# Four layer-norm scalings of the gate input z: from VectorE, in one block, to ScalarE, one after each of four half-scans

## The chip, the cores and the metric

The kernel runs on 8 cores of one Trainium2 chip as one launch. The time is the device time of the slowest core, in microseconds (us). Each core computes one half of the 512 tokens of one of four sequences, so the cores do the same work on different data and don't wait for each other.

## The reference

For each token x (512 channels) and its context (256 channels), a selective state-space layer (Mamba) and a mixture of experts follow each other, each behind a tanh gate:

```python
x = x + tanh(g_xattn) * ssm(ctx, z=layernorm(x))
x = x + tanh(g_ffn) * moe(layernorm(x))      # 8 experts, top 2, and a shared one

# ssm, per channel e (512) and state n (16):
delta = softplus(dt_proj @ dt_lo + dt_b)
state = state * exp(delta * A) + delta * u * B[n]
y     = sum_n state * C[n] + D * u
y     = y * silu(z)                          # z = (x - mean) * rstd
```

What matters here is `z`: the two operands of the layer norm, mean and 1/sqrt(var + eps), are per channel row in the layout used (128 partitions x 4 chunks, normalised over 512 elements), and the kernel needs z and its sigmoid for the first 256 columns of each of the 4 chunks.

## The kernel before

There is no scheduler. Each engine has a list of steps, written out by a Python generator (`order_on_dve`, `order_on_act`, `order_on_pool`, `order_on_pe`), and runs it strictly in that order. Semaphores carry the dependences. An instruction that waits holds up everything behind it on its engine.

The 512 channels are 4 chunks of 128. For the 256 tokens before its own, a core needs only the state at their end. That is the lead: 32 units (8 for each chunk). Unit i is a TensorE product (`arg`, L1209), an exponential on ScalarE (`exp_unit`, L804), a product on VectorE (`multiply_unit`, L968) and, for each two units, a sum over tokens on TensorE (`sum_lead`, L1225). Three PSUM banks are used in turn, so `arg` of unit i waits for the product of unit i-3. After the 8 units of chunk c, ScalarE copies the sums out of PSUM (`evacuate_lead_sum`, step "sums" c, L796), TensorE lays them out (`pick_states`, "pick" c, L1238), and VectorE makes from them the first states (`start_states`, "start" c, L977, tile h0). GpSimd adds these to the inputs of the scan (`inject`, L692).

The own 256 tokens are scanned in 16 blocks, each of two half-scans of 128x512 (`scan_half`, L988). The decays of a half are two exponentials on ScalarE (`exp_decay`, L825), made three halves ahead. GpSimd makes the inputs of a block (`outer`, L675) and multiplies the states by C (`weigh`, L699), TensorE sums over states (`sum_blocks`, L1263), VectorE gates (`gate`, L1004, L1008). On VectorE the list alternates: half-scan k, product of unit 11 + k, and "start" 1 stands between the product of unit 17 and half-scan 7. ScalarE's list follows VectorE's: at the product of unit k it makes the exponential of unit k + 3, at half-scan k the decays of half k + 3, and "sums" 1 stands at the product of unit 15, ahead of the exponential of unit 18.

Of z: VectorE makes mean and variance (`z_mv`), GpSimd raises the variance to -1/2 (`scale_z` of GpSimd, L637 and L639, tile z_rstd), VectorE scales the four chunks (`scale_z` of VectorE, L938, subtract and multiply with two operands per partition), in one block between the product of unit 9 and "start" 0. ScalarE then makes the sigmoid by exp, log and exp at half-scans 5, 8 and 10 (`Z_AFTER_HALF`), and GpSimd multiplies it by z (L652).

Of the kernel before, what the change touches and what calls it, by code (L numbers as in the profile page):

```python
# [5 lines left out]
ALU = mybir.AluOpType  # L6
ACT = mybir.ActivationFunctionType
# [4 lines left out]
P = 128  # L12
NB = 4
L = 512
HALF = L // 2
# [3 lines left out]
NW = DM // P  # L19
# [41 lines left out]
AFTER_GATE_ON_ACT = {0: ("scan", 22), 1: ("scan", 27), 2: ("scan", 30)}  # L61
EXPS_AHEAD, DECAYS_AHEAD = 3, 3
DECAYS_FROM = 4
Z_AFTER_HALF = {5: "exp_z", 8: "log_z", 10: "sigmoid_z"}
FOLD_FIRST_AT = 13
DU_ON_PE = {2: 3, 3: 5}
# [14 lines left out]
def order_on_dve():  # L81
    for c in range(NW):
        for k, step in enumerate(("delta", "suffix", "du", "keep")):
            yield step, c
            if (c, step) == (0, "suffix"):
                yield "mean", 0
            if c >= 1 and step == "keep":
                yield "clear", c - 1
            if c >= 2 or (c, step) == (1, "keep"):
                yield from (("multiply", i) for i in range(*(FIRST_MULTIPLIES[c, step])))  # L90
    yield from (("z", c) for c in range(NW))
    yield "start", 0
    yield from (("multiply", i) for i in range(START_AFTER, AHEAD))
    for j in range(N_BLOCKS):
        first, last = units_until(j), units_until(j + 1)
        middle = (first + last + 1) // 2
        yield "scan", HALVES * j
        if j in WEIGHED_ON_DVE:
            yield "weigh", HALVES * j
        yield from (("multiply", i) for i in range(first, middle))  # L100
        if HALVES * j in GATE_AT:
            yield "gate", GATE_AT[HALVES * j]
        if j % BLOCKS == BLOCKS - 1 and j + 1 < N_BLOCKS:
            yield "start", j // BLOCKS + 1
        yield "scan", HALVES * j + 1
        if j in WEIGHED_ON_DVE:
            yield "weigh", HALVES * j + 1
        yield from (("multiply", i) for i in range(middle, last))
        if HALVES * j + 1 in GATE_AT:
            yield "gate", GATE_AT[HALVES * j + 1]  # L110
    yield "gate", NW - 1


def order_on_act():

    decays = 0
    for c in range(2):
        yield "abs", c
        yield "exp_abs", c
        yield "log", c  # L120
    yield "abs", 2
    yield "exp_abs", 2
    yield "exp", 0
    yield "du", 0
    yield "log", 2
    yield "exp", 1
    yield "exp", 2
    yield "du", 1
    yield "abs", 3
    for what, k in order_on_dve():  # L130
        if what == "multiply":
            if k == 1:
                yield "exp_abs", 3
            if k == 2:
                yield "log", 3
            if k == DU_ON_ACT[2]:
                yield "du", 2
            if k == DU_ON_ACT[3]:
                yield "du", 3
            if k % UNITS == UNITS - 1 and k < len(LEADS) - 1 and SUMS_FIRST:  # L140
                yield "sums", k // UNITS
            if k + EXPS_AHEAD < len(LEADS):
                yield "exp", k + EXPS_AHEAD
            if k % UNITS == UNITS - 1 and k < len(LEADS) - 1 and not SUMS_FIRST:
                yield "sums", k // UNITS
            if k >= DECAYS_FROM and decays < DECAYS_AHEAD * S_HALF:
                yield "decay", decays
                decays += 1
                if decays == 2:
                    yield "first", 0  # L150
            if k == len(LEADS) - 1:
                yield "sums", NW - 1
        if what == ("weigh" if k // HALVES in WEIGHED_ON_DVE else "scan"):
            for h in (h for h in range(DECAYS_AHEAD, N_HALVES) if decay_before(h) == k):
                if (h + HALVES) % (BLOCKS * HALVES) == 0 and h + HALVES < N_HALVES:
                    yield "first", (h + HALVES) // (BLOCKS * HALVES)
                yield "decay", S_HALF * h
                yield "decay", S_HALF * h + 1
            if k >= ROWS_FROM and k - ROWS_FROM < NE:
                yield "row_sum", k - ROWS_FROM  # L160
        if what == "scan" and k in Z_AFTER_HALF:
            yield Z_AFTER_HALF[k], 0
        if what in ("scan", "weigh"):
            for c in (c for c, at in AFTER_GATE_ON_ACT.items() if at == (what, k)):
                yield "square", c
# [158 lines left out]
def mamba_moe_kernel(nc, xz, xT, ctxT, per_partition, in_wT, dt_wT, dt_b, down_w, down_rows, up_w, up_b, out):  # L324
    bc_dram = nc.dram_tensor("bc_scratch", (2 * NS, HALF), F32, kind="Internal").ap()

    with ExitStack() as ctx:
        def sb(name, shape, dt=F32):
            return ctx.enter_context(nc.sbuf_tensor(name, shape, dt))
# [78 lines left out]
        z = sb("z", [P, NW, L])  # L408
        z_stats = sb("z_stats", [P, NW, 6])
        z_mv = sb("z_mv", [P, NW, 2])  # L410
        z_rstd = sb("z_rstd", [P, NW])
        z_gate = sb("z_gate", [P, NW, HALF])
        down_rows_in = states[:, 0:BLOCKS].rearrange("p j w -> p (j w)").rearrange("p (e d) -> p e d", d=DM)
        shared_rows_in = z[:, TT]
# [90 lines left out]
        z_scaled = sem("z_scaled")  # L505
# [23 lines left out]
        z_scale = sem("z_scale")  # L529
# [73 lines left out]
        def _(pool):  # L603
# [30 lines left out]
            def scale_z():  # L634

                pool.wait_ge(z_step, NW + 1)
                nc.gpsimd.tensor_scalar(z_rstd[:], z_mv[:, :, 1], EPS, None, ALU.add).then_inc(z_scale, 1)  # L637
                pool.wait_ge(z_scale, 1)
                nc.gpsimd.tensor_tensor(z_rstd[:], z_rstd[:], minus_half.broadcast_to([P, NW]), ALU.pow).then_inc(z_scale, 1)  # L639

            def centre_x():

# [79 lines left out]
        def _(act):  # L722
# [45 lines left out]

            act.wait_ge(pool_consts, POOL_CONSTS)

            def exp_z():

                act.wait_ge(z_scaled, NW)
                nc.scalar.activation(z_gate[:], z[:, :, 0:HALF], ACT.Exp, scale=-1.0).then_inc(z_act, 1)
# [25 lines left out]
            def exp_unit(i):  # L800

                act.wait_ge(arg_done, i + 1)
                bank = ps[:, LEAD_BANKS[i % len(LEAD_BANKS)], :]
                nc.scalar.activation(bank, bank, ACT.Exp).then_inc(lead_exp, 1)  # L804
# [40 lines left out]
            for what, k in order_on_act():  # L845
                if what == "row_sum":
                    sum_rows(k)
                if what == "square":
                    square(k)
                if what == "abs":  # L850
                    abs_of(k)
                if what == "exp_abs":
                    exp_abs_of(k)
                if what == "log":
                    log_of(k)
                if what == "du":
                    evacuate_dut(k)
                if what == "exp":
                    exp_unit(k)
                if what == "exp_z":  # L860
                    exp_z()
                if what == "log_z":
                    log_z()
                if what == "sigmoid_z":
                    sigmoid_z()
                if what == "sums":
                    evacuate_lead_sum(k)
                if what == "first":
                    exp_first(k)
                if what == "decay":  # L870
                    exp_decay(k)
# [24 lines left out]
        def _(dve):  # L896
# [34 lines left out]
            def make_suffix(c):  # L931
                dve.wait_ge(delta_ready, c + 1)
                nc.vector.tensor_tensor_scan(suffix[:, c, 0:HALF - 1][:, ::-1], ones[:, 0:HALF - 1], ps[:, DT_BANKS[c], 1:HALF][:, ::-1],
                                             0.0, ALU.mult, ALU.add).then_inc(suffix_ready, 1)

            def scale_z(c):
                dve.wait_ge(z_scale, 2)
                nc.vector.tensor_scalar(z[:, c, 0:HALF], z[:, c, 0:HALF], z_mv[:, c, 0:1], z_rstd[:, c:c + 1], ALU.subtract, ALU.mult  # L938
                                        ).then_inc(z_scaled, 1)

            def keep_mean():
                dve.wait_ge(stat_done, 2)
# [68 lines left out]
            for what, k in order_on_dve():  # L1011
                if what == "delta":
                    make_delta(k)
                if what == "suffix":
                    make_suffix(k)
                if what == "du":
                    make_du(k)
                if what == "mean":
                    keep_mean()
                if what == "z":  # L1020
                    scale_z(k)
                if what == "keep":
                    keep_delta(k)
                if what == "multiply":
                    multiply_unit(k)
                if what == "clear":
                    clear_decay(k)
                if what == "start":
                    start_states(k)
                if what == "scan":  # L1030
                    scan_half(k)
                if what == "weigh":
                    weigh_half(k)
                if what == "gate":
                    gate(k)
# [438 lines left out]
```

## Time and profile before

| | us |
|---|---|
| median of 3 runs (141.12 to 141.37) | 141.37 |
| the profiled execution | 141.32 |
| span of its slowest core, from first to last instruction | 139.6 |
| spans of its eight cores | 139.0 to 139.6 |
| busy in that span: TensorE, VectorE, GpSimd, ScalarE | 124.4, 112.7, 100.5, 84.3 |

The granted TensorE clock is full (1.00) on all cores but one with 0.999. The span leaves out 1.7 us of the profiled time. In the rows an instruction is named by engine (PE is TensorE, DVE VectorE, ACT ScalarE, POOL GpSimd), line, output <- inputs. "x2" after a row's shapes means that two neighbouring instructions were merged. On ScalarE and VectorE neighbouring instructions overlap by some 0.1 us, so the step from one start to the next (the pitch) is shorter than the duration.

### The profile page before, as it was taken

Reading aid. Unit: us, or ns where it says so; the run is one execution under the profiler, and the core shown is the slowest. Engines: PE = TensorE matmul, PEld = TensorE weight load, DVE = VectorE, ACT = ScalarE, POOL = GpSimd, SP = SyncE. Lnnn points to the kernel's source line nnn. Section 1 sums busy time; section 2 is a strip of 40 time slices with the busy share of each in tenths; the row PEclk is TensorE's granted clock in tenths of the full one; section 3 lists DMA queues with packets and bytes.
Section 4 is the critical chain, followed back from the end, with each engine's and each line's share of the span. In section 5 each row is a group of like instructions: output and inputs, shape, how many; then the busy total and the mean of one; then the engine's idle time right before and its main releaser. Section 6 shows DMA issues by size and latency. Waiting matters only on the chain.

```text
span 139.6 us, 2220 instructions; the slowest of 8 cores (139.0 to 139.6 us)
## 1 busy us (share of the span) xinstructions
PE 124.4 (89%) x724; PEld 67.3 (48%) x724; DVE 112.7 (81%) x190; ACT 84.3 (60%) x177; POOL 100.5 (72%) x81
## 2 busy tenths in 40 slices
PE   6989968879989887985599999999999999999990
PEld 6635504424435223521245445785767788444430
DVE  6009992899999999999999999769990289989872
ACT  3119459988594879999773596469991145431000
POOL 5699977619995999799999999999980027630000
PEclk9999999999999999999999999999999999999999
DMA  3999700489997043898540595000000000000101
GB/s 126 175 291 296 285 3 9 150 129 205 338 274 208 25 89 73 221 272 321 154 80 0 160 343 180 1 0 0 0 5 0 0 2 0 5 0 0 75 0 75
DMA packets 5775, 15.94 MB, mean 114 GB/s; under 512 B 586, under 2 KB 1386, under 8 KB 5124
## 3 DMA queue, kind: packets, MB, share of 16 engines
q1 hardware_dynamic: 5764, 15.80, 40.5%
q8 instruction: 6, 0.10, 0.3%
q14 instruction: 5, 0.04, 0.1%
HBM read 11.05 MB, written 0.56 MB: 83 GB/s over the span
## 4 chain that ended last, share of the span: by engine, by line
PE 45%; DVE 32%; issue 10%; DMA 4%; ACT 4%; SPq 1%; DVEq 1%
PE ps L1343 12%; PE ps L1398 11%; PE ps L1263 8%; DVE lead L968 7%; DVE states L988 7%; DVE u L913 6%; DMA states<-in_ctxT 4%; PE ps L1209 4%; DVE ps L988 3%; DVE z L938 2%; PE ps L1225 2%; DVE states L994 2%; PE ps L1327 1%; PE ps L1401 1%; PE ps L1320 1%
## 5 line engine op out<-in xcount | busy, mean ns | idle before, releaser
L1209 PE MATMUL ps<-diag_a,suffix 128*128 128x512 f32 x64 | 33.6, 625 | 2.8 <-DVE lead L968 1.9
L675 POOL TENSOR_TENSOR states<-dd_own,b_own 128x1024 f32<-128x1024 f32 x12 | 28.1, 2366 | 4.3 <-DMA dd_own<-dd 4.3
L825 ACT ACTIVATE ps<-dd_own,per_p 128x255 f32<-128x255 f32 x64 | 27.9, 468 | 4.1 <-DVE states L988 2.8
L804 ACT ACTIVATE ps<-ps 128x512 f32<-128x512 f32 x32 | 18.6, 585 | 11.8 <-PE ps L1209 11.8
L988 DVE TENSOR_TENSOR_SCAN states<-ps,states 128x512 f32<-128x512 f32 x20 | 24.2, 1208 | 0.0
L699 POOL TENSOR_TENSOR states<-states,c_own 128x1024 f32<-128x1024 f32 x10 | 23.5, 2363 | 0.0
L968 DVE TENSOR_TENSOR lead<-ps,du_t 128x512 f32<-128x512 f32 x32 | 21.4, 671 | 0.3 <-ACT ps L804 0.2
L1343 PE MATMUL ps<-x,w_down 128*128 128x256 f32 x72 | 17.6, 388 | 0.3 <-issue 0.3
L1209 PEld LDWEIGHTS ps<-diag_a,suffix 128*128 128x128 f32 x64 | 10.1, 189 | 12.5 <-issue 11.4
L1398 PE MATMUL ps<-w_up,diag_a 128*128 128x512 f32 x36 | 15.9, 592 | 0.0
L655 POOL TENSOR_TENSOR diag_a<-ident,per_p 128x2048 f32<-128x2048 f32 x4 | 14.3, 3613 | 0.8 <-ACT per_p L727 0.8
L1343 PEld LDWEIGHTS ps<-x,w_down 128*128 128x128 f32 x72 | 13.0, 190 | 2.8 <-issue 1.3
L1225 PEld LDWEIGHTS ps<-lead,b_t 128*32 128x32 f32 x256 | 6.0, 108 | 16.2 <-DVE lead L968 13.2
L1225 PE MATMUL ps<-lead,b_t 128*32 128x128 f32 x256 | 10.3, 278 | 3.9 <-DVE lead L968 3.8
L1137 DVE SCALAR_TENSOR_TENSOR z<-ps,gated_share,z 128x512 f32<-128x512 f32 x16 | 12.0, 749 | 1.5
L913 DVE SCALAR_TENSOR_TENSOR u<-ps,per_p,u 128x511 f32<-128x511 f32 (+2 forms) x12 | 8.2, 744 | 5.6 <-ACT u L731 5.5
L1263 PE MATMUL ps<-states,fold 128*32 128x256 f32 x96 | 10.5, 381 | 0.1
L1398 PEld LDWEIGHTS ps<-w_up,diag_a 128*128 128x128 f32 x36 | 6.8, 190 | 7.7 <-issue 5.7
L675 POOL TENSOR_TENSOR diag_a<-dd_own,b_own 128x1024 f32<-128x1024 f32 x4 | 9.4, 2356 | 0.0
L719 POOL TENSOR_TENSOR diag_a<-diag_a,dd 128x256 f32<-128x256 f32 x9 | 6.3, 733 | 3.9 <-ACT dd L881 2.3
L988 DVE TENSOR_TENSOR_SCAN diag_a<-ps,diag_a 128x512 f32<-128x512 f32 x6 | 7.2, 1219 | 1.7 <-POOL diag_a L692 1.1
L1155 PE MATMUL ps<-states 128*128 128x512 f32 x16 | 8.1, 650 | 0.4 <-DMA states<-in_ctxT 0.4
(141 smaller groups left out, 182.4 us busy)
## 6 DMA issues: line engine op xcount, KB each, us to landing
dd_own<-dd SPq DMA_DIRECT2D x16, 256.0 KB, 5.2
w_down<-in_down_w SPq DMA_DIRECT2D x2, 1152.0 KB, 10.2
states<-in_down_rows SPq DMA_DIRECT2D x1, 2048.0 KB, 8.8
w_up<-in_up_w SPq DMA_DIRECT2D x1, 1280.0 KB
z<-in_xz SPq DMA_DIRECT2D x1, 1024.0 KB, 10.3
w_up<-in_up_w SPq DMA_DIRECT2D x1, 1024.0 KB
states<-in_in_wT SPq DMA_DIRECT2D x2, 256.0 KB, 3.7
states<-in_ctxT SPq DMA_DIRECT2D x2, 256.0 KB, 4.5
```

The lines of the kernel that those rows point to most:

```text
L675: nc.gpsimd.tensor_tensor(block_states(j).rearrange("p (s l) -> p s l", l=HALF), dd_own[:, j % DD_RING, 1, None, :].broadcast_to([P, OWN, ...
L699: nc.gpsimd.tensor_tensor(block_states(j), block_states(j), c_own[:], ALU.mult).then_inc(weighed_pool, 1)
L804: nc.scalar.activation(bank, bank, ACT.Exp).then_inc(lead_exp, 1)
L825: nc.scalar.activation(decay_bank(h)[:, k * HALF + 1:(k + 1) * HALF], dd_own[:, j % DD_RING, 0, 1:HALF], ACT.Exp, scale=a_own[:, j, s:s + ...
L913: ins = nc.vector.scalar_tensor_tensor(u[:, c, d:], ps[:, IN_BANKS[c], 0:L - d], conv_taps[:, c, TAPS - 1 - d:TAPS - d], u[:, c, d:], ALU. ...
L968: nc.vector.tensor_tensor(lead[:, i % LEAD_RING].rearrange("p (n e) -> p n e", e=P), ps[:, LEAD_BANKS[i % len(LEAD_BANKS)], :].rearrange(" ...
L988: nc.vector.tensor_tensor_scan(to, decay_bank(h), half_states(h), 0.0, ALU.mult, ALU.add).then_inc(scanned, 1)
L1209: nc.tensor.matmul(ps[:, bank, :], suffix[:, c, t * P:(t + 1) * P], diag_a[:, c, g * GROUP:(g + 1) * GROUP, :].rearrange("p n e -> p (n e) ...
L1225: last = nc.tensor.matmul(ps[n * BLOCK:(n + 1) * BLOCK, LEAD_SUM_BANK, g * P:(g + 1) * P], b_t[:, t, g * GROUP + n:g * GROUP + n + 1].broa ...
L1263: last = nc.tensor.matmul(ps[quadrants[r], Y_BANK, 0:HALF], fold[:], block_states(BLOCKS * c + r)[:, s * HALF:(s + 1) * HALF], start=False ...
L1343: last = nc.tensor.matmul(ps[:, DOWN_BANKS[e], at:at + HALF], w_down[:, c, e, :], x2[:, c, :], start=c == 0 and (e == NX or e % 2 == 0), s ...
L1398: last = nc.tensor.matmul(o, h[:, e, tile], w_up[:, e, :], start=True, stop=e < NX)
```

## The change

VectorE loses the four scalings. ScalarE gets four activations of the kind Identity with the same shapes, z * z_rstd + z_shift, where z_shift = -mean * rstd is made by two new small instructions of GpSimd. They stand behind the decays that follow half-scans 1, 2, 3 and 4.

```diff
+Z_SCALED_AFTER_HALF = {1: 0, 2: 1, 3: 2, 4: 3}
 Z_AFTER_HALF = {5: "exp_z", 8: "log_z", 10: "sigmoid_z"}
...
-    yield from (("z", c) for c in range(NW))
     yield "start", 0
...
+        if what == "scan" and k in Z_SCALED_AFTER_HALF:
+            yield "scale_z", Z_SCALED_AFTER_HALF[k]
...
                 nc.gpsimd.tensor_tensor(z_rstd[:], z_rstd[:], minus_half.broadcast_to([P, NW]), ALU.pow).then_inc(z_scale, 1)
+                pool.wait_ge(z_scale, 2)
+                nc.gpsimd.tensor_tensor(z_shift[:], z_mv[:, :, 0], z_rstd[:], ALU.mult).then_inc(z_scale, 1)
+                pool.wait_ge(z_scale, 3)
+                nc.gpsimd.tensor_scalar(z_shift[:], z_shift[:], -1.0, None, ALU.mult).then_inc(z_scale, 1)
...
+            def scale_z(c):
+
+                act.wait_ge(z_scale, 4)
+                nc.scalar.activation(z[:, c, 0:HALF], z[:, c, 0:HALF], ACT.Identity, scale=z_rstd[:, c:c + 1], bias=z_shift[:, c:c + 1]
+                                     ).then_inc(z_scaled, 1)
...
-            def scale_z(c):
-                dve.wait_ge(z_scale, 2)
-                nc.vector.tensor_scalar(z[:, c, 0:HALF], z[:, c, 0:HALF], z_mv[:, c, 0:1], z_rstd[:, c:c + 1], ALU.subtract, ALU.mult
-                                        ).then_inc(z_scaled, 1)
```

On VectorE the place is between the last lead products ahead of the scans (units 8 and 9, `lead`) and the first states (`h`). Before:

```order
L968 TENSOR_TENSOR lead<-ps,du_t 128x512
L949 COPY dd<-ps 128x256
L960 MEMSET ps 128x2
L968 TENSOR_TENSOR lead<-ps,du_t 128x512
L938 TENSOR_SCALAR z<-z,z_mv,z_rstd 128x256 x4
L977 SCALAR_TENSOR_TENSOR h<-ps,per_p,first 128x16
```

And after:

```order
L978 TENSOR_TENSOR lead<-ps,du_t 128x512
L959 COPY dd<-ps 128x256
L970 MEMSET ps 128x2
L978 TENSOR_TENSOR lead<-ps,du_t 128x512
L987 SCALAR_TENSOR_TENSOR h<-ps,per_p,first 128x16
```

"start" 0 now stands directly behind the product of unit 9.

On ScalarE the place is from the exponential of unit 14 (first row) to "sums" 1 (last row). `ps<-ps` is the exponential of a unit, `ps<-dd_own,per_p` are the decays of a half, `first` is a factor of the first states. Before:

```order
L804 ACTIVATE ps<-ps 128x512
L825 ACTIVATE ps<-dd_own,per_p 128x255 x2
L804 ACTIVATE ps<-ps 128x512
L825 ACTIVATE ps<-dd_own,per_p 128x255 x2
L804 ACTIVATE ps<-ps 128x512
L810 ACTIVATE first<-first 128x16
L825 ACTIVATE ps<-dd_own,per_p 128x255 x2
L804 ACTIVATE ps<-ps 128x512
L825 ACTIVATE ps<-dd_own,per_p 128x255 x2
L796 ACTIVATE lead_sum<-ps 128x4x128
```

And after, from the decays that follow the exponential of unit 14:

```order
L838 ACTIVATE ps<-dd_own,per_p 128x255 x2
L781 ACTIVATE z<-z,z_shift,z_rstd 128x256
L817 ACTIVATE ps<-ps 128x512
L838 ACTIVATE ps<-dd_own,per_p 128x255 x2
L781 ACTIVATE z<-z,z_shift,z_rstd 128x256
L817 ACTIVATE ps<-ps 128x512
L823 ACTIVATE first<-first 128x16
L838 ACTIVATE ps<-dd_own,per_p 128x255 x2
L781 ACTIVATE z<-z,z_shift,z_rstd 128x256
L817 ACTIVATE ps<-ps 128x512
L838 ACTIVATE ps<-dd_own,per_p 128x255 x2
L781 ACTIVATE z<-z,z_shift,z_rstd 128x256
```

All four scalings stand between the exponential of unit 14 and "sums" 1; the last is directly ahead of it. TensorE's list is unchanged, and GpSimd's has only the two small instructions more, ahead of diag_d (L662).

## Rows read from the trace of the kernel before

**Rows 1.** Windows, the stretch named first: busy us (instructions) of PE, PEld, DVE, ACT, POOL; clock; DMA

```profile
44.00:56.50 12.50, 10.60 (x82) 4.46 (x72) 12.50 (x16) 10.54 (x25) 11.98 (x7) 1.00 0.41 90
56.50:71.00 14.50, 10.63 (x80) 3.69 (x79) 14.20 (x21) 13.37 (x28) 14.15 (x8) 1.00 0.76 228
71.00:82.00 11.00, 10.91 (x100) 5.39 (x100) 10.73 (x17) 6.51 (x16) 11.00 (x7) 1.00 0.42 119
82.00:108.60 26.60, 26.30 (x195) 18.04 (x192) 19.79 (x24) 18.49 (x48) 22.19 (x12) 1.00 0.15 51
```

**Rows 2.** Timeline of VectorE: start, us, line, tiles, [idle before]

```profile
40.11 0.69 DVE L968 TENSOR_TENSOR lead<-ps,du_t 128x512 f32<-128x512 f32 x1
40.72 3.12 DVE L938 TENSOR_SCALAR z<-z,z_mv,z_rstd 128x256 f32<-128x256 f32 x4
43.76 0.22 DVE L977 SCALAR_TENSOR_TENSOR h<-ps,per_p,first 128x16 f32<-128x16 f32 x1
...
55.91 0.66 DVE L968 TENSOR_TENSOR lead<-ps,du_t 128x512 f32<-128x512 f32 x1
56.49 0.22 DVE L977 SCALAR_TENSOR_TENSOR h<-ps,per_p,first 128x16 f32<-128x16 f32 x1
...
80.74 0.67 DVE L968 TENSOR_TENSOR lead<-ps,du_t 128x512 f32<-128x512 f32 x1
```

**Rows 3.** The scalings on VectorE: durations min/median/max, first and last start

```profile
L938 DVE TENSOR_SCALAR z<-z,z_mv,z_rstd x4: 401/404/2150, 40.7 to 43.4; 128x256 f32<-128x256 f32 x4
```

**Rows 4.** Timeline of TensorE

```profile
41.64 1.06 PE L1238 MATMUL ps<-pick,lead_sum 128*128 128x4 f32 x8 [0.68 <-ACT lead_sum L796]
...
46.35 0.64 PE L1225 MATMUL ps<-lead,b_t 128*32 128x128 f32 x16 [0.20 <-DVE lead L968]
...
55.34 1.06 PE L1238 MATMUL ps<-pick,lead_sum 128*128 128x4 f32 x8 [0.44 <-ACT lead_sum L796]
...
64.67 0.64 PE L1225 MATMUL ps<-lead,b_t 128*32 128x128 f32 x16 [1.58 <-DVE lead L968]
...
81.46 0.64 PE L1225 MATMUL ps<-lead,b_t 128*32 128x128 f32 x16
```

**Rows 5.** Timeline of ScalarE

```profile
46.22 0.56 ACT L804 ACTIVATE ps<-ps 128x512 f32<-128x512 f32 x1
...
48.08 0.58 ACT L804 ACTIVATE ps<-ps 128x512 f32<-128x512 f32 x1 [0.51 <-PE ps L1209]
...
51.51 0.58 ACT L804 ACTIVATE ps<-ps 128x512 f32<-128x512 f32 x1 [0.79 <-PE ps L1209]
...
54.18 1.10 ACT L796 ACTIVATE lead_sum<-ps 128x512 f32<-128x512 f32 x1
55.06 0.71 ACT L804 ACTIVATE ps<-ps 128x512 f32<-128x512 f32 x1
```

**Rows 6.** ScalarE's instructions by line and form: busy, mean ns

```profile
L731 ACT ACTIVATE u<-ps,per_p 128x512 f32<-128x512 f32 x4 | 3.1, 774 | 3.5 <-PE ps L1155 3.3
L767 ACT ACTIVATE dd<-dd,consts 128x512 f32<-128x512 f32 x4 | 2.9, 716 | 0.1
L763 ACT ACTIVATE dd<-dd 128x512 f32<-128x512 f32 x4 | 2.5, 628 | 0.1
L759 ACT ACTIVATE dd<-ps 128x512 f32<-128x512 f32 x4 | 2.4, 588 | 0.0
L837 ACT ACTIVATE dd<-x 128x256 f32<-128x256 f32 x4 | 1.6, 403 | 4.5 <-DVE x L1008 4.5
```

**Rows 7.** Timeline of GpSimd

```profile
21.80 0.23 POOL L637 TENSOR_SCALAR z_rstd<-z_mv 128x4 f32<-128x4 f32 x1 [0.79 <-DVE z_mv L923]
...
30.89 7.01 POOL L675 TENSOR_TENSOR states<-dd_own,b_own 128x1024 f32<-128x1024 f32 x3 [4.20 <-DMA dd_own<-dd]
...
38.02 4.70 POOL L675 TENSOR_TENSOR states<-dd_own,b_own 128x1024 f32<-128x1024 f32 x2
44.13 0.23 POOL L692 TENSOR_TENSOR states<-states,h 128x16 f32<-128x16 f32 x1 [1.41 <-DVE h L977]
...
56.85 0.23 POOL L692 TENSOR_TENSOR states<-states,h 128x16 f32<-128x16 f32 x1 [0.75 <-DVE h L977]
```

More of the change, by code:

```diff
@@ L411, in mamba_moe_kernel @@
         z_rstd = sb("z_rstd", [P, NW])
+        z_shift = sb("z_shift", [P, NW])
         z_gate = sb("z_gate", [P, NW, HALF])
@@ L859, in _ @@
                     exp_unit(k)
+                if what == "scale_z":
+                    scale_z(k)
                 if what == "exp_z":
@@ L1019, in _ @@
                     keep_mean()
-                if what == "z":
-                    scale_z(k)
                 if what == "keep":
```

## The prediction

> **What bounds the kernel now.** I read the windows by stage first, to see which engine has no idle time where, then the timelines of the engines that wait for each other around the two "start" steps, and last the costs by form.
>
> From 44.0 to 56.5 us VectorE is busy 12.50 of 12.50 us, and ScalarE 10.54 [rows 1]. From 56.5 to 71.0 VectorE, GpSimd and ScalarE are all near full (14.20, 14.15, 13.37 of 14.5). From 71 on TensorE has the end: busy 10.91 of 11.0, then 26.30 of 26.6 [rows 1]. The handover is tight: the last lead product that TensorE can wait for in this stretch ends at 80.74 + 0.67 = 81.41 and the sum that reads it begins at 81.46 [rows 2, 4]. GpSimd has no idle time between 71 and 82 either (11.00 of 11.0) [rows 1]. It starts this long run at 56.85, when VectorE's h0 of chunk 1 (start 56.49) lets it inject [rows 2, 7]. So VectorE, GpSimd and TensorE all hang on "start" 1 at 56.49, and behind it none of them has slack worth speaking of. I therefore take the shift of "start" 1 as the shift of the end, one for one. "Start" 1 has two masters: VectorE's own queue (the product of unit 17 starts at 55.91, "start" 1 follows at the usual step of 0.58) and pick 1 on TensorE, which ends at 55.34 + 1.06 = 56.40 [rows 2, 4]. The margin of the second is only 0.09 us less a handover of about 0.04, so 0.05.
>
> **What VectorE loses.** The four scalings take 3.04 us, from 40.72 to h0 of chunk 0 at 43.76 [rows 2]. One of them has 2150 ns where the others have about 404 [rows 3]. It is the first, and it ends at 42.87, just behind GpSimd's two products that end at 38.02 + 4.70 = 42.72 [rows 7], so I read 1.75 us of it as waiting for GpSimd. (The Trainium skill, "SBUF — State Buffer", section "SBUF: two separate sides", describes such an exclusive lock on the ports that the two engines share; the trace agrees, with 0.15 us between the two ends.) It does not all come back, because "start" 0 also needs pick 0, which runs from 41.64 to 42.70 behind ScalarE's copy [rows 4]. VectorE will wait for that from 40.7 on and make h0 at about 42.75: **1.0 us earlier**, not 3.0. GpSimd is free at 42.72 and injects 1.0 us earlier too [rows 7]. The half-scans and products that follow (seven scans and the products of units 10 to 17 up to 56.49) are VectorE's own and keep their pace, since ScalarE makes its exponentials about two steps ahead. At the end of this run the product of unit 17 starts at 54.91 and VectorE could do "start" 1 at 55.49.
>
> **What GpSimd gains.** Two instructions on 128x4 elements, each as the 0.23 us of the similar addition [rows 7], with their waits some 0.6 us. They shift what follows up to a wait of 4.20 us for the transfers at 30.89 [rows 7], which hides them. Without that cover they would delay the first products of the scan by 0.6.
>
> **What ScalarE gains, the term that decides.** ScalarE's exponential of unit 13 at 46.22 has no wait ahead of it and stands before every scaling. It doesn't get earlier: its unit's product on TensorE comes behind pick 0, which hasn't moved. From there to "sums" 1 at 54.18 ScalarE has 7.96 us, of which it idles 0.51 and 0.79, both times for TensorE's product of a unit (the idle times of rows at 48.08 and 51.51) [rows 5]. Into this stretch go all four scalings.
>
> How long is one? No row shows this form, so I build it. An activation of 128x256 from SBUF to SBUF with constants as operands takes 403 ns (L837). An operand per partition costs extra: for 128x512, 716 against 628 ns for a bias (L767, L763), 88 ns. Both scale and bias cost 774 against 588 (L731, L759), 186 ns [rows 6]. So 403 + 186 = 589 ns, and with the usual overlap of 0.10 a pitch of **0.49 us**. From below, the bound is 403 ns without any extra, a pitch of 0.31. From above, each of the four waits for a semaphore may cost 0.05 more, a pitch of 0.54. I take 0.49, since L731 has exactly these two operands. Four are 1.96 us.
>
> The Trainium skill ("ScalarE: Activation LUTs", section "Step-by-step: what each stage is for") calls this scale and bias free, one fused step ahead of the lookup. Taken for the time too, that is the bound of 0.31 us, and the sum would be smaller by 0.72. The rows speak against it as a statement about time.
>
> How much idle time can they fill? The 0.79 wholly: VectorE's lead products are 1.0 us earlier, so TensorE's product is long there. Of the 0.51 only 0.21: TensorE waits 0.20 us for VectorE at 46.35 and is otherwise busy from pick 0 on, so its next product comes only 0.2 earlier [rows 4, 5]. Filled: 1.00. So "sums" 1 starts 1.96 - 1.00 = **0.96 us later**, at 55.14. Its copy (1.10) and pick 1 (1.06) follow as before [rows 4, 5], pick 1 ends at 57.36, and "start" 1 runs at about 57.40 instead of 56.49: +0.96 less the margin of 0.05, **+0.91**. VectorE stands idle from 55.5 to 57.4 at "start" 1, because half-scan 7 is queued behind it. It gives back the 1.0 us that it had won, and 0.9 more.
>
> **The sum.** Start 0: -1.0. Wait at start 1: +1.9. Net +0.9 on the span. Later nothing is late that wasn't: ScalarE's log, exp and decays between 56 and 71 are 0.9 later, just as VectorE. Against the profiled execution's own 141.32 us (span 139.6 and 1.7 around it) this is 142.2, and the median of 141.37 says the same within 0.05. I predict **142.2 us**.
>
> **The rivals.**
>
> A. The scaling is cheap (pitch 0.31). Then 1.24 - 1.00 - 0.05 = +0.19, 141.5 us: within 0.2% (0.28 us, about what a measurement of this kernel can tell). The form L837 speaks for it, L731 and L767 against.
>
> B. Faster: the win of 1.0 us at "start" 0 is kept, because ScalarE absorbs the scalings before "sums" 1. ScalarE is busy only 60% of the span (84.3 of 139.6), and 10.54 of 12.5 between 44 and 56.5 [rows 1]: 1.96 us more almost fit there. Then 140.3 us. Against it: the idle time that lies ahead of 46.22 or behind "sums" 1 cannot be used. The place is ScalarE's queue up to "sums" 1. It decides at a pitch of (1.00 + 0.05) / 4 = 0.26 us: below it the kernel gets faster, above it slower. The whole 1.0 would need scalings of nearly nothing, or that the 0.51 and 0.79 were not all the slack, for instance if TensorE's products came a further 1 us earlier.
>
> C. Slack behind "start" 1 that I don't see takes up a part. GpSimd's and TensorE's idle times after 71 us sum to 0.4 us [rows 1], so at most about half: +0.4 to +0.5, 141.8 us. VectorE's share of the handover at 81.41 to 81.46 speaks against it [rows 2, 4].
>
> D. More than the sum. TensorE idles in front of pick 1 for about 2.4 us, where it was 0.44 [rows 4]. The longest such idle time here, 1.58 us, was passed at a full clock [rows 1, 4], a longer one in this part has no row. A lower clock for the next few products would cost perhaps 0.5 us more, since VectorE waits there: 142.7 us.
>
> E. The 2150 ns is the scaling's own work and all 3.04 us come back at the end: 138.3 us. Pick 0 at 42.70 and the one long scaling out of four speak against it.
>
> **How the numbers follow.** Forecast (+0.5 to +1.3): 0.65. C at under +0.5: 0.08. D: 0.05. A: 0.10. B: 0.11, E: 0.01. Slower is the forecast with C and D, 0.78. Same is A, 0.10. Faster is B and E, 0.12. The range leaves out B and E, and the far end of D: 141.4 (just below A) to 142.8.
>
> **What the profile after would show.** h0 of chunk 0 at about 42.75, with VectorE idle for 2 us ahead of it. The scalings on ScalarE at 0.58 us each and no idle time in front of the exponential of unit 16. The copy of the lead sums at about 55.1, pick 1 at 56.3, h0 of chunk 1 at 57.4 with VectorE idle 1.9 us for pick 1. From there all rows at +0.9, to the end. I'm wrong if ScalarE's scalings are much shorter than 0.58, if "sums" 1 isn't the last thing that "start" 1 waits for, or if the delay shrinks between 57 and 82 us.

## The result: slower, 142.79 us against 141.37

Median of four runs 142.79 us (142.69 to 143.15), before 141.37. The ratio is 1.0109, 95% interval 1.0087 to 1.013. I had forecast 142.2. The direction was right, but the loss was 1.4 to 1.5 us and not 0.8. The median lies at the upper edge of my range (141.4 to 142.8), and the ratio puts the time (141.37 x 1.0109 = 142.9) just above it. Some executions, of the kernel before too, show a lower clock on the cores of one die and take several us longer; the ratios here and below are made without them.

The spans of the cores tell more than the median. Before they were 139.0 to 139.6 us, with a clock of 0.999 or 1.000. The profile after, core by core (span, mean granted TensorE clock):

```profile
core 0: 140.0 us, clock 0.987
core 1: 141.0 us, clock 0.975
core 2: 140.2 us, clock 0.988
core 3: 139.5 us, clock 0.985
core 4: 139.7 us, clock 0.984
core 5: 141.0 us, clock 0.976
core 6: 140.5 us, clock 0.987
core 7: 140.1 us, clock 0.986
```

Every core has lost some clock, and the two with the least are the slowest. VectorE's timeline of core 1, to be read against [rows 2]:

```profile
39.85 0.69 DVE L978 TENSOR_TENSOR lead<-ps,du_t 128x512 f32<-128x512 f32 x1
42.47 0.23 DVE L987 SCALAR_TENSOR_TENSOR h<-ps,per_p,first 128x16 f32<-128x16 f32 x1 [1.93 <-PE ps L1246]
...
54.62 0.67 DVE L978 TENSOR_TENSOR lead<-ps,du_t 128x512 f32<-128x512 f32 x1
57.84 0.23 DVE L987 SCALAR_TENSOR_TENSOR h<-ps,per_p,first 128x16 f32<-128x16 f32 x1 [2.55 <-PE ps L1246]
```

"Start" 0 comes 2.62 us behind the start of the product of unit 9, where it was 43.76 - 40.11 = 3.65 [rows 2]: 1.03 earlier, as forecast. VectorE then idles 2.55 us at "start" 1 for pick 1. From "start" 0 to "start" 1 there are 15.37 us on core 1 and 15.38 on core 5, and 14.56 to 14.67 on the six others. Before it was 12.73 on all eight. The forecast, 57.40 - 42.75, was 14.65. So the six others fit it, and the two slowest cores have 0.7 to 0.8 more. The next distance, from "start" 1 to "start" 2, has grown too, which I had not forecast: from 15.87 to 16.9 and 17.0 on these two cores, and to between 16.05 and 16.25 on the six others.

ScalarE of core 1, against [rows 5]:

```profile
47.55 0.58 ACT L817 ACTIVATE ps<-ps 128x512 f32<-128x512 f32 x1 [0.24 <-PE ps L1217]
48.05 0.87 ACT L838 ACTIVATE ps<-dd_own,per_p 128x255 f32<-128x255 f32 x2
48.85 0.59 ACT L781 ACTIVATE z<-z,z_shift,z_rstd 128x256 f32<-128x256 f32 x1
49.34 0.58 ACT L817 ACTIVATE ps<-ps 128x512 f32<-128x512 f32 x1
...
54.35 0.58 ACT L781 ACTIVATE z<-z,z_shift,z_rstd 128x256 f32<-128x256 f32 x1
54.84 1.04 ACT L809 ACTIVATE lead_sum<-ps 128x512 f32<-128x512 f32 x1
```

A scaling takes 0.58 to 0.59 us with a pitch of 0.49, the idle time of 0.79 is gone, and of the 0.51 there is 0.24 left. This core runs 0.26 us earlier than the rows of before from the start (39.85 against 40.11 for the product of unit 9 [rows 2]), so 54.84 is 55.10 on their scale; the forecast was 55.14. What I had not got is on TensorE. Its timeline on core 1, against [rows 4], and the windows around it (busy PE, PEld, DVE, ACT, POOL; then the clock):

```profile
52.49 1.13 PE L1217 MATMUL ps<-diag_a,suffix 128*128 128x512 f32 x2
55.94 1.87 PE L1246 MATMUL ps<-pick,lead_sum 128*128 128x4 f32 x8 [2.31 <-ACT lead_sum L809]
57.66 2.05 PE L1217 MATMUL ps<-diag_a,suffix 128*128 128x512 f32 x2
```

```profile
50.00:53.50 3.50, 2.87 (x21) 0.97 (x20) 3.50 (x6) 3.50 (x9) 3.50 (x4) 1.00 0.42 80
53.50:56.00 2.50, 0.19 (x2) 0.07 (x1) 1.79 (x3) 2.50 (x6) 1.32 (x1) 0.90 0.18 32
56.00:62.00 6.00, 6.00 (x28) 3.56 (x29) 4.16 (x6) 3.50 (x7) 3.78 (x3) 0.50 0.93 246
62.00:64.00 2.00, 2.00 (x20) 0.62 (x19) 1.32 (x2) 1.36 (x4) 2.00 (x2) 0.92 1.05 310
```

TensorE idles 2.31 us ahead of pick 1, as forecast (2.4). Towards the end of that time the granted clock falls from 1.00 to 0.50, that is from 2.4 to 1.2 GHz, and stays there until about 62.3 us. Pick 1 takes 1.87 us instead of 1.06. On core 0 the fall comes later, behind pick 1:

```profile
56.05 1.05 PE L1246 MATMUL ps<-pick,lead_sum 128*128 128x4 f32 x8 [2.32 <-ACT lead_sum L809]
56.96 1.11 PE L1217 MATMUL ps<-diag_a,suffix 128*128 128x512 f32 x2
57.99 1.08 PE L1233 MATMUL ps<-lead,b_t 128*32 128x128 f32 x16
```

There pick 1 has its old duration, and only what follows is slow. All eight cores show such a fall in this profile: on cores 1 and 5 ahead of pick 1, on core 2 at its end (1.16 us), on the others behind it.

### The profile page after: what moved, and what is told of

Its sections match the earlier page's. It is cut to its first block, busy times and chain, and to the rows that moved or that the text cites. A ratio compares the mean times of both kernels' runs of the same rounds, so it can differ in the third digit from the quotient of the medians.

```text
span 141.0 us, 2222 instructions; the slowest of 8 cores (139.5 to 141.0 us)
## 1 busy us (share of the span) xinstructions
PE 125.2 (89%) x724; PEld 68.4 (48%) x724; DVE 110.1 (78%) x186; ACT 86.2 (61%) x181; POOL 100.9 (72%) x83
## 4 chain that ended last, share of the span: by engine, by line
PE 61%; ACT 18%; DVE 11%; DMA 4%; issue 3%; SPq 1%; DVEq 0%
PE ps L1217 13%; PE ps L1351 12%; PE ps L1406 11%; PE ps L1271 9%; DVE u L928 6%; ACT ps L838 6%; PE ps L1233 4%; DMA states<-in_ctxT 4%; ACT ps L817 4%; PE ps L1246 4%; ACT lead_sum L809 2%; ACT z L781 1%; PE ps L1265 1%; PE ps L1335 1%; PE ps L1409 1%
## 5 line engine op out<-in xcount | busy, mean ns | idle before, releaser
L1217 PE MATMUL ps<-diag_a,suffix 128*128 128x512 f32 x64 | 34.9, 652 | 2.6 <-DVE lead L978 1.9
L1217 PEld LDWEIGHTS ps<-diag_a,suffix 128*128 128x128 f32 x64 | 10.9, 200 | 12.2 <-issue 11.3
L662 POOL TENSOR_TENSOR diag_a<-ident,per_p 128x2048 f32<-128x2048 f32 x4 | 14.3, 3608 | 1.7 <-ACT per_p L734 1.7
L1271 PE MATMUL ps<-states,fold 128*32 128x256 f32 x96 | 9.7, 381 | 0.0
L1163 PE MATMUL ps<-states 128*128 128x512 f32 x16 | 7.4, 605 | 0.9 <-DMA states<-in_ctxT 0.9
L1246 PE MATMUL ps<-pick,lead_sum 128*128 128x4 f32 x32 | 5.0, 281 | 3.4 <-ACT lead_sum L809 3.4
```

The lines of the kernel that those rows point to most:

```text
L1217: nc.tensor.matmul(ps[:, bank, :], suffix[:, c, t * P:(t + 1) * P], diag_a[:, c, g * GROUP:(g + 1) * GROUP, :].rearrange("p n e -> p (n e) ...
L1271: last = nc.tensor.matmul(ps[quadrants[r], Y_BANK, 0:HALF], fold[:], block_states(BLOCKS * c + r)[:, s * HALF:(s + 1) * HALF], start=False ...
```

## The experiments

Each ratio is against the kernel before on the same chip. The chips differ in their own level: 143.9 us for the kernel before on that of warm, early4, two_two and scalar_alone (there the clock was also lower in the last 20 us, 0.86 from 120 to 135 on the slowest core of warm, which has the delay, and 0.83 on that of early4, which has not), 141.8 on those of the others. So only ratios and distances inside a core are compared.

### Unneeded products against the idle time (warm, warm2)

```diff
             def pick_states(c):
 
-                pe.wait_ge(lead_sum_ready, c + 1)
+                if c == 1:
+                    pe.wait_ge(h0_ready, c)
+                    keep_warm(9)
...
+                pe.wait_ge(lead_sum_ready, c + 1)
                 for r in range(BLOCKS):
```

> The changed kernel with nine unneeded TensorE products (128x128, into a free part of PSUM) ahead of pick 1, where TensorE idled 2.31 us. Nothing else is touched, and nothing of the computation. Theory (the delay of sums 1 costs 0.9 us, and the clock that falls after the idle time costs the further 0.6 to 0.8 on the cores that it hits before pick 1): granted clock 0.999 to 1.000 on all cores, pick 1 takes 1.06 us on all, start 0 to start 1 is 14.6 us on all eight cores, and the time is 142.2 us, ratio 1.006. Rival (the clock is no cause, ScalarE's extra work explains all): the time stays at 142.8, ratio 1.010, whatever the clock does.

Ratio 1.0063 (1.0048 to 1.0077). The profile (TensorE, slowest core; each of the nine products counts as two instructions):

```profile
53.57 2.17 PE L1155 MATMUL ps<-ones 128*128 128x128 f32 x18
56.16 1.02 PE L1249 MATMUL ps<-pick,lead_sum 128*128 128x4 f32 x8 [0.42 <-ACT lead_sum L809]
```

From "start" 0 to "start" 1 all eight cores have 14.63 or 14.64 us, and the clock is 1.00 on all from 50 to 70 us. Only the mean clock of the whole span is not the expected 0.999 (it is 0.976 to 0.991), because of this chip's last 20 us. The ratio is the one expected; 141.37 times it is 142.26 us, my forecast. A second pair of runs put it beside the changed kernel on one chip.

> The changed kernel once more, on the same chip as the next three. Theory (the delay of 0.91 us and, where the clock falls ahead of pick 1 on some core, 0.6 to 0.8 more): start 0 to start 1 is 14.6 us on cores that keep the clock up to pick 1 and 15.4 on the others, ratio 1.010. Rival (the further 0.6 us was chance of one chip): ratio 1.006 as with the unneeded products.

> The changed kernel with nine unneeded TensorE products ahead of pick 1, beside the changed kernel on one chip. Theory: no fall of the clock near pick 1, 14.6 us from start 0 to start 1 on all cores, ratio 1.006, some 0.3 to 0.4% below the changed kernel. Rival (the clock is no cause): the same ratio as the changed kernel.

The changed kernel: ratio 1.0088 (1.0054 to 1.0121), and 14.56 to 14.68 us on four cores, 14.94 to 15.32 on four. With the products: 1.0026 (0.9989 to 1.0063), 14.63 to 14.66 on all. They are 0.6% apart, where I had expected 0.3 to 0.4%, and the two intervals overlap a little. The windows of warm2 on its slowest core show the clock held:

```profile
53.50:56.00 2.50, 2.50 (x21) 2.02 (x18) 2.50 (x4) 2.50 (x7) 2.30 (x1) 1.00 0.33 76
56.00:58.00 2.00, 1.58 (x15) 1.42 (x14) 0.25 (x1) 2.00 (x4) 0.00 (x0) 1.00 0.60 98
```

The size comes out more sharply inside the cores, from "start" 0 to the last instruction (the span less the time of "start" 0):

| | cores | us |
|---|---|---|
| before | 8 | 95.7 to 95.9 |
| warm2 | 8 | 97.6 to 97.7 |
| the changed kernel (both profiles), pick 1 of 1.05 to 1.16 us | 10 | 97.4 to 97.7 |
| the changed kernel, pick 1 of 1.44 to 1.87 us | 6 | 98.4 to 98.8 |

So the delay costs 1.8 us in here and 0.8 net of the 1.0 that "start" 0 is earlier, near the 0.9 of the sum. The clock costs 0.8 to 1.2 us more on the cores where it falls ahead of pick 1 or inside it, and nothing at the end on those where it falls behind: core 6 of the second profile kept the full clock throughout and has 97.5, like the others of its row. The part beyond the 0.8 to 0.9 us is the clock's.

### Fewer scalings ahead of "sums" 1 (early4, two_two, one_three)

```diff
-Z_SCALED_AFTER_HALF = {1: 0, 2: 1, 3: 2, 4: 3}
+Z_SCALED_AFTER_HALF = {}                          # two_two {1: 2, 3: 3}, one_three {1: 1, 2: 2, 3: 3}
+Z_SCALED_BEFORE_EXP = {3: 0, 4: 1, 6: 2, 8: 3}    # two_two {3: 0, 6: 1}, one_three {6: 0}
...
+            if k + EXPS_AHEAD in Z_SCALED_BEFORE_EXP:
+                yield "scale_z", Z_SCALED_BEFORE_EXP[k + EXPS_AHEAD]
             if k + EXPS_AHEAD < len(LEADS):
                 yield "exp", k + EXPS_AHEAD
```

> The changed kernel with the four scalings on ScalarE moved up into its idle times, ahead of the exponentials of units 3, 4, 6 and 8 (idle 0.67, 0.51, 0.79 and 0.66 us before, for a pitch of 0.49 each). Nothing of the computation is changed. Theory (what counts is what stands in ScalarE's queue between the exponential of unit 13 and sums 1): sums 1 is not late, start 1 is VectorE's own again, 12.7 us after start 0, the win of 1.0 us at start 0 reaches the end, clock full, 140.4 us, ratio 0.993. Rival (ScalarE has no room for 1.96 us more before 57 us, wherever it stands, or the delayed exponentials of units 3 to 8 hold VectorE up): 141.4 or more.

> The changed kernel with two of the four scalings moved up, ahead of the exponentials of units 3 and 6, and two left, after half-scans 1 and 3. Theory (0.49 us for each scaling that stays, less 1.05 for idle time and margin): start 1 at 2 x 0.49 - 1.05 = -0.07 against before, TensorE idles about 1.3 us ahead of pick 1, clock full, 141.3 us, ratio 0.9995. Rival (the loss is all clock and falls away whole as soon as the idle time is short): ratio 0.993, as with none left.

> One scaling moved up, ahead of the exponential of unit 6, three left after half-scans 1, 2 and 3. Theory: start 1 is 3 x 0.49 - 1.05 = 0.42 us later than before, 14.1 us after start 0; TensorE idles about 1.8 us ahead of pick 1. If the clock holds: ratio 1.003. If it falls as in the changed kernel: 1.006 to 1.008, which would say that the idle time for that lies between 1.3 (two left, where it held) and 1.8 us here.

| scalings ahead of "sums" 1 | start 0 to start 1, most cores | expected | ratio |
|---|---|---|---|
| 0 (early4) | 12.73 to 12.74 (8 of 8) | 12.7 | 0.9937 (0.9919 to 0.9955) |
| 2 (two_two) | 13.57 to 13.58 (8) | 13.7 | 0.9994 (0.9982 to 1.0007) |
| 3 (one_three) | 14.08 to 14.11 (7; one 14.27) | 14.1 | 1.0057 (1.0021 to 1.0093) |
| 4 (the change) | 14.56 to 14.67 (6; two 15.4) | 14.65 | 1.0109 (1.0087 to 1.013) |

From two to four scalings the distance grows by about 0.50 us for each, the pitch of one. With none, "start" 1 is VectorE's own, and the whole 1.0 us of "start" 0 arrives at the end (0.9 by the ratio here, 1.1 in early4_again below). So it is not ScalarE's total work that costs, but what stands between the exponential of unit 13 and "sums" 1. On the clock my expectation for two_two failed: in the profile it fell on two of eight cores, behind pick 1, after an idle time of 1.33 us. Core 4 of that run (second window: 56 to 58 us, with 0.72):

```profile
54.96 1.05 PE L1249 MATMUL ps<-pick,lead_sum 128*128 128x4 f32 x8 [1.33 <-ACT lead_sum L812]
```

```profile
53.50:56.00 2.50, 1.17 (x10) 1.04 (x10) 1.80 (x3) 2.50 (x5) 1.34 (x1) 1.00 0.36 53
56.00:58.00 2.00, 2.00 (x20) 0.83 (x19) 1.95 (x4) 2.00 (x5) 1.57 (x2) 0.72 0.87 263
58.00:60.00 2.00, 2.00 (x3) 0.97 (x4) 2.00 (x3) 0.43 (x2) 2.00 (x2) 0.50 1.11 351
```

In one_three, after 1.84 to 1.86 us, it fell on five cores and held on three. So one idle time by its length alone does not say whether the clock falls, and the border between 1.3 and 1.8 us that I had looked for is not there. Before, 1.58 us passed without [rows 4]. The ratio of one_three, 1.0057, lies between my two figures for it, 1.003 and 1.006, and does not tell them apart.

### ScalarE's part alone (scalar_alone)

The kernel before, with four activations of the same form from z into z_gate:

```diff
+            def copy_z(c):
+                act.wait_ge(z_scaled, NW)
+                nc.scalar.activation(z_gate[:, c], z[:, c, 0:HALF], ACT.Identity, scale=z_rstd[:, c:c + 1], bias=z_mv[:, c, 0:1]
+                                     ).then_inc(z_copied, 1)
```

> The kernel before, with VectorE's four scalings in place, and on ScalarE after half-scans 1 to 4 four unneeded activations of the same form (Identity, scale and bias per partition, 128x256 from z into z_gate, which is overwritten later). The output is not changed. It is ScalarE's part of the change alone. Theory: start 0 stays, of ScalarE's idle times only the 0.79 us can be filled since VectorE is not earlier, sums 1 is 1.96 - 0.79 = 1.17 later, start 1 1.12 later, 13.85 us after start 0; TensorE idles 0.44 + 1.17 = 1.6 us ahead of pick 1, about the 1.58 that was passed at full clock, so 142.5 us, ratio 1.008. Rival (ScalarE has idle time enough, only the removal on VectorE and the clock matter): ratio 1.000.

13.82 to 13.85 us from "start" 0 to "start" 1 on all cores (expected 13.85), TensorE's idle time 1.59 to 1.60 us. Ratio 1.0109 (1.0072 to 1.0146), above the 1.008 expected; the interval still holds 1.008, and the clock fell here too, on six of eight cores, behind pick 1. So ScalarE's part costs 1.1 us at "start" 1 with VectorE's scalings in place, and 1.9 with them gone, because VectorE is then 1.0 earlier at the same wait and only 0.2 us more of ScalarE's idle time can be filled.

### The price of the operands (constants)

```diff
-                nc.scalar.activation(z[:, c, 0:HALF], z[:, c, 0:HALF], ACT.Identity, scale=z_rstd[:, c:c + 1], bias=z_shift[:, c:c + 1]
+                nc.scalar.activation(z[:, c, 0:HALF], z[:, c, 0:HALF], ACT.Copy, scale=1.0
                                      ).then_inc(z_scaled, 1)
```

> The changed kernel with constants instead of the two operands per partition: the four activations of 128x256 stay at their places as copies, so z is left unscaled. Theory (an operand per partition costs 0.09 us, a copy of this form 0.40 with a pitch of 0.31): sums 1 is 4 x 0.31 - 1.00 = 0.24 later, start 1 comes 12.73 + 1.02 + 0.19 = 13.9 us after start 0, on cores whose clock holds up to there; ratio 1.001 to 1.003. Rival (the form's cost does not hang on its operands): 14.6 us, ratio 1.006 to 1.010.

The four activations by line and form (busy us, mean ns), first of the changed kernel, then with constants:

```profile
L781 ACT ACTIVATE z<-z,z_shift,z_rstd 128x256 f32<-128x256 f32 x4 | 2.3, 585 | 0.0
```

```profile
L781 ACT ACTIVATE z<-z 128x256 f32<-128x256 f32 x4 | 1.6, 403 | 0.0
```

585 against 403 ns: 91 ns for each of the two operands per partition, if both cost the same, and my 589 was near. The edit also turns Identity into Copy. That the function makes the difference is not ruled out by this run alone, but the 403 ns are also those of another function, the squares of L837 [rows 6]. The distance is 13.83 to 13.85 on seven cores (expected 13.9; one has 13.98), the ratio 1.000 (0.9967 to 1.0032), though the clock fell on five cores here, after 1.60 us. The Trainium skill ("ScalarE: Activation LUTs", section "Step-by-step: what each stage is for") calls scale and bias a free step ahead of the lookup; in time they were not free here. The Trainium skill ("ScalarE: Activation LUTs", section "What ACT_TABLE_LOAD costs") has about 93 ns for each operand per partition, and the trace agrees with its 91.

### Which engine holds the end (light_gpsimd)

The kernel before, with most of GpSimd's product of sigmoid and z left out:

```diff
-                nc.gpsimd.tensor_tensor(z_gate[:], z_gate[:], z[:, :, 0:HALF], ALU.mult).then_inc(z_ready, 1)
+                nc.gpsimd.tensor_tensor(z_gate[:, :, 0:4], z_gate[:, :, 0:4], z[:, :, 0:4], ALU.mult).then_inc(z_ready, 1)
```

> The kernel before, with GpSimd's product of the sigmoid and z on 4 of 256 columns of each chunk instead of all, so 2.1 us less in GpSimd's unbroken run; most of this product is left out of the computation. Theory (from its first injection at 56.85 to its weighing of block 11 at 97.16 GpSimd sets the end, and TensorE's queue is close behind): the end comes earlier, by 0.5 to 1.1 us until VectorE or TensorE bind, ratio 0.992 to 0.996. Rival (TensorE alone sets the end from 71 us on, as the prediction had it): ratio 1.000.

Ratio 0.991 (0.9876 to 0.9943), 1.2 us, a little more than expected. All "start" distances are as before (12.73, 15.87, 17.80), and from "start" 3 to the end there are 48.2 us instead of 49.4. The place is the two sums of states of chunk 2 on TensorE. Before, with GpSimd's weighings (of blocks 10 and 11, then 12 to 14), both of core 1:

```profile
95.42 3.89 PE L1263 MATMUL ps<-states,fold 128*32 128x256 f32 x32
99.24 1.56 PE L1343 MATMUL ps<-x,w_down 128*128 128x256 f32 x6
```

```profile
92.57 4.67 POOL L699 TENSOR_TENSOR states<-states,c_own 128x1024 f32<-128x1024 f32 x2
97.21 7.00 POOL L699 TENSOR_TENSOR diag_a<-diag_a,c_own 128x1024 f32<-128x1024 f32 x3
```

And with the light product, TensorE:

```profile
96.03 2.82 PE L1263 MATMUL ps<-states,fold 128*32 128x256 f32 x32
98.78 1.56 PE L1343 MATMUL ps<-x,w_down 128*128 128x256 f32 x6
```

The row merges the two sums, 16 products each. The 32 take 3.82 us to the next row before and 2.75 here. The first 16 and the last 16 use different columns of the array. Sixteen by themselves take 1.85 us to the next row (the following sum on core 1 before, 102.06 to 103.91), so in 2.75 the two halves overlapped. Before, the last 16 had to wait for GpSimd's weighing of block 11, which ends at 92.57 + 4.67 = 97.24. Busy TensorE rows hid that wait.

### The other side of "sums" 1 (late, late_again, early4_again)

```diff
-Z_SCALED_AFTER_HALF = {1: 0, 2: 1, 3: 2, 4: 3}
-Z_AFTER_HALF = {5: "exp_z", 8: "log_z", 10: "sigmoid_z"}
+Z_SCALED_AFTER_HALF = {5: 0, 6: 1, 7: 2, 8: 3}
+Z_AFTER_HALF = {9: "exp_z", 11: "log_z", 13: "sigmoid_z"}
```

> The four scalings on ScalarE, but behind sums 1, after half-scans 5 to 8, and the exp, log and exp of the sigmoid after half-scans 9, 11 and 13. Nothing of the computation is changed. Theory: start 1 is VectorE's own, 12.7 us after start 0, so 1.0 us early; then ScalarE, busy 13.37 of 14.5 us between 56.5 and 71 before, gets 1.96 us more against 1.13 us of idle time, so sums 2 is 0.8 later than it could be, less 0.2 of margin: of the 1.0 us about 0.4 is left at start 2, ratio 0.997. Rival (only the place ahead of sums 1 hurts): ratio 0.993.

Ratio 0.9915 (0.9884 to 0.9947): my expectation of 0.997 is outside, the rival's 0.993 inside. "Start" 1 to "start" 2 kept its 15.87 to 15.89 us (behind it, "start" 3 came 0.2 us later, without effect at the end). I had overlooked that moving the sigmoid takes its last activation (1.05 us) behind "sums" 2, here on the slowest core:

```profile
69.88 1.09 ACT L809 ACTIVATE lead_sum<-ps 128x512 f32<-128x512 f32 x1
...
72.17 1.05 ACT L797 ACTIVATE z_gate<-z_gate 128x1024 f32<-128x1024 f32 x1
```

So ScalarE had about 1.0 us more to do before "sums" 2, not 2.0, and its 1.13 us of idle time covered it.

> The four scalings in ScalarE's idle times ahead of the exponentials of units 3, 4, 6 and 8, beside the late placing on one chip. Theory: both keep the 1.0 us of start 0 up to start 1; ratio 0.993. Rival: the later placing is better by more than 0.2%, which would ask for a cause of its own.

> The four scalings behind sums 1 once more, beside the early placing on one chip. Theory, as mended after its first run (ScalarE has 15.87 us between start 1 and start 2 and fills its last idle time there, sums 2 is still in time): ratio 0.993, the same as the early placing. Rival: better by over 0.2%.

0.9924 (0.989 to 0.9959) and 0.9921 (0.9881 to 0.9961): no difference. Both beat the kernel before by 0.8%, some 1.1 us. Against the changed kernel the late placing gained 1.7% on the one chip that ran both (0.9915 and 1.0088).

## Why the prediction was wrong in part, step by step

- **VectorE's gain of 1.0 us at "start" 0: right.** 1.03 measured. Pick 0 bounds it, and VectorE waits 1.93 us for it.
- **GpSimd's two small instructions: right.** 0.20 and 0.24 us, and the wait for the transfers is 3.61 us (core 1) instead of 4.20 (core 5 [rows 7]).
- **ScalarE's term, +1.9 at "start" 1: right.** Pitch 0.49, distance 14.56 to 14.67 against 14.65, and with the clock held 14.63 to 14.66 on every core.
- **The clock: the step that failed.** It was rival D, at "perhaps 0.5 us more" with a chance of 0.05, since an idle time of 1.58 us had passed at a full clock. The clock fell on all eight cores of the profiled execution. On two it fell ahead of pick 1 and cost 0.81 us there and 1.0 to 1.2 at the end, and the time is that of the slowest core. In each of the four runs timed with the result, at least one core had a mean clock of 0.976 or less. I took the one row of before as if it bounded what a longer idle time does, so the sum had no term for the clock, and I did not count that each of eight cores can be hit and the worst one sets the time.
- **"None of them has slack", one for one to the end: wrong in its reason, nearly right in its number.** GpSimd's unbroken run from injecting chunk 1 to weighing block 11 sets the end (light_gpsimd), and TensorE's own queue had slack against it, 0.84 us on core 1. My sum of 0.4 us of idle time after 71 us for GpSimd and TensorE was misread: it is TensorE's alone (0.09 and 0.3), and GpSimd idles 4.4 us more between 82 and 108.6 (22.19 busy of 26.6 [rows 1]), all of it behind its last weighing, which ends at 104.21. On core 1 this is visible. GpSimd and TensorE after:

```profile
75.08 0.23 POOL L699 TENSOR_TENSOR states<-states,h 128x16 f32<-128x16 f32 x1 [0.25 <-DVE h L987]
94.20 4.67 POOL L706 TENSOR_TENSOR states<-states,c_own 128x1024 f32<-128x1024 f32 x2
98.83 7.02 POOL L706 TENSOR_TENSOR diag_a<-diag_a,c_own 128x1024 f32<-128x1024 f32 x3
```

```profile
97.88 3.04 PE L1271 MATMUL ps<-states,fold 128*32 128x256 f32 x32
100.86 1.56 PE L1351 MATMUL ps<-x,w_down 128*128 128x256 f32 x6
```

TensorE reaches these sums 2.46 us late (95.42 to 97.88), but GpSimd only 1.62 (97.21 to 98.83), and the next row is 1.62 late (99.24 to 100.86). So 0.84 us was absorbed. GpSimd's 1.62 are 1.32 of "start" 1 (56.52 to 57.84 on this core), 0.25 of waiting for "start" 2, late through the slow products behind pick 1, and 0.05 besides. The last row of products is still 1.62 late (135.13 to 136.75), and the span is 1.4 longer; some 0.2 us are gone behind it, and why stays open.

Rival B (the win is kept) was not what this placing does, but is what the placings on either side of it do. A was settled by the price of the operands. Against E, "start" 0 came only 1.03 us earlier and waited for pick 0; that the 2150 ns were a wait for GpSimd was tested by no run. C's slack exists, on TensorE and not on GpSimd, so it helps against the clock's part (nothing was lost at the end where the clock fell behind pick 1) and not against the delay itself.

What stays open: what decides on which core, and how early, the clock falls. Ahead of pick 1 it fell on two of eight cores with an idle time of 1.33 us, on five and six of eight with 1.60 (constants, scalar_alone), on five of eight with 1.85 and on fifteen of sixteen with 2.3; in the second profile of the changed kernel core 6 passed 2.3 us at full clock.

## What to carry to other kernels

Before moving work to an engine that is "60% busy", write out its queue up to the next thing that another engine waits for, and count only the idle time inside that stretch; here the change cost 1% with the four instructions in one place and gained 0.8% with them a few places earlier or later. When a delay leaves TensorE idle, price the clock as well, on the slowest of all cores, and treat a shorter idle time that passed unharmed as no bound. If two engines both look full towards the end, lighten one and see: busy rows can hide a wait.

## What the runs showed of the hardware

- The clock after TensorE had stood for 2.3 us was 0.50 for some 3 to 7 us, on a part of the cores ahead of the next product and on others behind it, in one and the same execution. It cost 0.8 to 1.2 us at the end on the former and nothing on the latter.
- An operand per partition on ScalarE cost 91 ns in a 128x256 activation (585 against 403 ns for two), and 88 and 93 ns for 128x512 [rows 6], so it did not grow with the columns.
- Sums of 128x32 products into different column groups of the array overlapped: 32 of them in 2.75 us where the two halves one after the other took 3.82.
